# Second mixture's results weighted on ScalarE and added into two sums in DRAM by the scatter

**Profiler page.** One profiled execution on the slowest core, in us unless ns is written; L12 is line 12 of the kernel. 1 busy time (PEld: TensorE's weight loads), 2 busy tenths in 40 slices (PEclk: granted clock), 3 DMA queues, 4 the chain that ended last, 5 costly groups with the idle time before them and its releaser, 6 DMA issues.

```text
span 743.0 us, 13250 instructions
## 1 busy us (share of the span) xinstructions
PE 563.8 (76%) x3440; PEld 490.9 (66%) x3440; DVE 491.7 (66%) x1663; ACT 309.7 (42%) x720; POOL 310.8 (42%) x384
## 2 busy tenths in 40 slices
PE   3777897667878851689763799999599999999700
PEld 2545674456778750478652578888499999999600
DVE  4599886847545427977676788767455656555358
ACT  2677764122445430254421445444245454545300
POOL 3335345572355564531345787300024545454500
PEclk9899996569999985699975789999699999999955
DMA  7435301122564425400013356422234444444277
GB/s 248 168 129 180 118 1 45 51 103 82 163 197 146 146 100 201 157 1 2 30 58 112 128 168 221 132 64 68 60 90 135 131 132 129 131 131 133 78 305 274
DMA packets 57782, 91.97 MB, mean 124 GB/s; under 512 B 9328, under 2 KB 39984, under 8 KB 57712
## 3 DMA queue, kind: packets, MB, share of 16 engines
q1 hardware_dynamic: 46960, 61.35, 26.6%
q0 software_dynamic: 10752, 29.77, 10.5%
HBM read 54.90 MB, written 36.18 MB: 123 GB/s over the span
## 4 chain that ended last, share of the span: by engine, by line
PE 50%; DVE 26%; issue 6%; DMA 6%; ACT 5%; POOL 3%; SPq 2%; DVEq 0%; ACTq 0%; POOLq 0%
DVE x L1351 5%; PE pair_bank L1457 5%; PE gu_bank L1457 5%; PE gu_bank L1458 5%; PE gu_bank L1459 5%; PE pair_bank L1458 4%; PE pair_bank L1459 4%; PE bank L1733 3%; PE bank L1457 3%; PE bank L1458 3%; PE bank L1459 3%; DMA xs<-x_rows 2%; POOL rstd L579 2%; DVE bn L926 2%; DVE xn L945 2%
## 5 line engine op out<-in xcount | busy, mean ns | idle before, releaser
L631 POOL DMA_INDIRECT y_rows<-ysb,dst x128 | 122.8, 959 | 218.4 <-ACT ysb L803 194.9
L608 POOL DMA_INDIRECT x_rows<-xn,xidx x96 | 101.8, 1060 | 27.5 <-issue 27.2
L579 POOL TENSOR_TENSOR rstd<-ve,mhalf 128x1 f32<-128x1 f32 x64 | 34.9, 552 | 141.7 <-DVE ve L938 141.6
L1304 DVE TENSOR_TENSOR sT_lo<-bank,sT_hi 128x512 fp32r<-128x512 f32 (+1 forms) x64 | 37.9, 592 | 80.9 <-ACT sT_hi L810 80.7
L1457 PE MATMUL gu_bank<-w,sx_hi 128*128 x256 | 85.0, 332 | 2.6 <-DVE sx_lo L1287 1.7
L1458 PE MATMUL gu_bank<-w,sx_hi 128*128 x256 | 79.3, 310 | 0.0
L1459 PE MATMUL gu_bank<-w,sx_lo 128*128 x256 | 79.3, 310 | 0.0
L803 ACT ACTIVATE ysb<-pair_bank 128x512 f32<-128x512 f32 x64 | 38.2, 598 | 64.0 <-PE pair_bank L1788 37.0
L796 ACT ACTIVATE sgs<-gu_bank 128x352 f32<-128x352 f32 (+1 forms) x64 | 27.8, 434 | 71.7 <-PE gu_bank L1459 70.8
L1351 DVE SCALAR_TENSOR_TENSOR x<-yg,wj,x 128x256 f32<-128x256 f32 x96 | 42.1, 512 | 22.8 <-DMA yg<-y_rows 22.8
L1457 PE MATMUL pair_bank<-w,sT_hi 128*128 x128 | 41.3, 323 | 13.8 <-issue 8.0
(11 more groups left out here) (278 smaller groups left out, 1721.4 us busy)
## 6 DMA issues: line engine op xcount, KB each, us to landing
xs<-x_rows SPq DMA_DIRECT2D x128, 132.0 KB
yg<-y_rows SPq DMA_DIRECT2D x24, 512.0 KB, 7.6
w_raw<-ffn_w SPq DMA_DIRECT2D x17, 384.0 KB, 3.6
raw<-ffn_w SPq DMA_DIRECT2D x22, 256.0 KB, 2.8
x_rows<-zeros SPq DMA_DIRECT2D x2, 2112.0 KB, 13.2
sh_raw<-ffn_w SPq DMA_DIRECT2D x6, 384.0 KB, 6.1
x<-x_in SPq DMA_DIRECT2D x4, 512.0 KB, 7.8
y_rows<-ysb,dst POOLq DMA_INDIRECT x128
```

Source lines behind the costliest of these rows:

```text
L579: pool.tensor_tensor(rstd[:, b:b + 1], ve[:, b:b + 1], mhalf[:, 0:1], ALU.pow)\
L608: pool.indirect_dma_start(x_rows[n], bass.IndirectOffsetOnAxis(ap=xidx[n][:, b, j:j + 1], axis=0), xn[n][:, b, :], None).then_inc(sent_ok[ ...
L631: pool.indirect_dma_start(y_rows[n], bass.IndirectOffsetOnAxis(ap=dst[:, s:s + 1], axis=0), ysb[n][:, i % 2, j * D:j * D + D], None).then_ ...
```

**Starting point.**

| what | value |
|---|---|
| device time, median of 3 runs | 744.26 us (741.51 to 748.68) |
| the profiled execution: time, and its span | 744.77 us, 743.0 us |
| PE, DVE busy | 563.8 us (76%), 491.7 us (66%) |
| ACT, POOL busy | 309.7 us (42%), 310.8 us (42%) |
| chain that ended last, by engine | PE 50%, DVE 26%, issue 6%, DMA 6%, ACT 5% |
| DMA | 91.97 MB, mean 124 GB/s |

**Task.**

```python
x = x + tanh(g_xattn[0]) * _L0_xattn_ref(_layernorm(x), ctx_2048, ...)
x = x + tanh(g_ffn[0])   * _L0_ffn_ref(_layernorm(x), ...)
x = x + tanh(g_xattn[1]) * _L1_xattn_ref(_layernorm(x), ...)
x = x + tanh(g_ffn[1])   * _L1_ffn_ref(_layernorm(x), ...)

def _L1_ffn_ref(x, gate_w, expert_gate_up, expert_down, shared_gate_up, shared_down, shared_gate_vec):
    topk_w, topk_idx = top_k(softmax(x @ gate_w.T), 4)
    topk_w = topk_w / topk_w.sum(-1, keepdims=True)
    combine = (one_hot(topk_idx, 16) * topk_w[..., None]).sum(1)
    shared = silu_mul(x @ shared_gate_up.T) @ shared_down.T * sigmoid(x @ shared_gate_vec.T)
    acc = 0
    for e in range(16):
        acc += (silu_mul(x @ expert_gate_up[e].T) @ expert_down[e].T) * combine[:, e:e+1]
    return shared + acc
```

**Patch.** In the second mixture each row now carries, beside the four experts, the four weights and its token's number (12 further values in place of 8). VectorE picks out of these the row's weight, row_w, and its destination, the token's row or, for an unused row, one of 128 rows ahead of them. ScalarE multiplies with row_w while it copies the result out of PSUM, in two halves. GpSimd scatters with addition into two sums in DRAM: the pair's first slot into y_sum[0], its second into y_sum[1]. A scatter waits until the one before into the same sum has landed. y_sum[1] and the first 128 rows of y_sum[0] are set to zero early in the kernel; the other rows of y_sum[0] are filled from x after the shared expert. At the end SyncE loads the two sums, the first into x itself, and VectorE adds the second.

```diff
@@ sync
+            sp.dma_start(y_sum[0][0:P, :], zeros[:, 0:D]).then_inc(sum_ok, 16)
+            sp.dma_start(y_sum[1].rearrange("(t p) d -> p t d", p=P),
+                         zeros[:, 0:D].unsqueeze(1).to_broadcast([P, NB + 1, D])).then_inc(sum_ok, 16)
...
             for i in range(3):
                 load_rows(1, i, first[i])
+            sp.wait_ge(shr["x"], SH_STEPS[0] + SH_STEPS[1] // 2)
+            sp.dma_start(sums_of(0, 0, NB), x[:]).then_inc(sum_ok, 16)
             for i in range(3, PAIRS[1]):
                 load_pair(1, i)
 
-            sp.wait_ge(spa["y"], PAIR0[1] + PAIRS[1])
-            for i in range(2):
-                sp.wait_ge(y_st[i], 16 * (PAIRS[0] + PAIRS[1]))
+            for j in range(2):
+                sp.wait_ge(y_st[j], 16 * (PAIRS[0] + PAIRS[1]))
+            for i in range(NB // 2):
+                sp.dma_start(x[:, 2 * i:2 * i + 2, :], sums_of(0, 2 * i, 2)).then_inc(yg1_ok[i], 16)
+                sp.dma_start(odd_sum[:, 2 * i:2 * i + 2, :], sums_of(1, 2 * i, 2)).then_inc(yg1_ok[i], 16)
             for b in range(NB):
-                sp.dma_start(yg[1][:, b:b + 1, :, :].rearrange("p b k d -> p b (k d)"),
-                             token_rows(1, b, 1)).then_inc(yg1_ok[b // 2], 16)
-            for b in range(NB):
-                sp.wait_ge(mixed, NB + b // 2 * 2 + 2)
+                sp.wait_ge(mixed, NB + b // 2 + 1)
                 sp.dma_start(out[b], x[:, b, :]).then_inc(out_ok, 16)
@@ gpsimd
+            def rows_added(i):
+                g = PAIR0[1] + i
                 pool.wait_ge(spa["dest"], g + 1)
                 pool.wait_ge(spa["y_sb"], g + 1)
+                if i == 0:
+                    pool.wait_ge(sum_ok, 16 * 3)
                 for j in range(2):
                     s = 2 * i + j
-                    pool.indirect_dma_start(y_rows[n], bass.IndirectOffsetOnAxis(ap=dst[:, s:s + 1], axis=0),
-                                            ysb[n][:, i % 2, j * D:j * D + D], None).then_inc(y_st[i % 2], 16)
+                    if i >= 1:
+                        pool.wait_ge(y_st[j], 16 * g)
+                    pool.indirect_dma_start(y_sum[j], bass.IndirectOffsetOnAxis(ap=dst[:, s:s + 1], axis=0),
+                                            ysb[1][:, i % 2, j * D:j * D + D], None, compute_op=ALU.add)\
+                        .then_inc(y_st[j], 16)
@@ scalar, rows_out, second mixture
-                if i >= 2:
-                    act.wait_ge(y_st[i % 2], 32 * (g // 2))
-                act.activation(ysb[n][:, i % 2, :], bank[6 + i % 2], ACT.Copy).then_inc(spa["y_sb"], 1)
+                act.wait_ge(spa["dest"], g + 1)
+                for j in range(2):
+                    if i >= 2:
+                        act.wait_ge(y_st[j], 16 * (g - 1))
+                    s = 2 * i + j
+                    last = act.activation(ysb[1][:, i % 2, j * D:j * D + D], bank[6 + i % 2][:, j * D:j * D + D],
+                                          ACT.Copy, scale=row_w[:, s:s + 1])
+                last.then_inc(spa["y_sb"], 1)
@@ vector
+            def weight_match(n, i):
+                settle(marks["match", n, i])
+                mark(dve.tensor_tensor(hit_w[:, i % 2, :, :], hit[:, i % 2, :, :],
+                                       xs[1][:, (PAIR0[1] + i) % 3, :, D + 4:D + 8], ALU.mult), ("weighed", i))
+                mark(dve.tensor_reduce(hit1[:, i % 2, :], hit[:, i % 2, :, :], AX_X, ALU.max), ("valid", i))
+
+            def weight_pick(n, i):
+                settle(marks["weighed", i])
+                mark(dve.tensor_reduce(row_w[:, 2 * i:2 * i + 2], hit_w[:, i % 2, :, :], AX_X, ALU.add), ("row_w", i))
+                settle(marks["valid", i])
+                mark(dve.tensor_tensor(hit1[:, i % 2, :], hit1[:, i % 2, :], xs[1][:, (PAIR0[1] + i) % 3, :, D + 8],
+                                       ALU.mult), ("token", i))
+
+            def token_out(n, i):
+                settle(marks["token", i])
+                dve.tensor_scalar(dst[:, 2 * i:2 * i + 2], hit1[:, i % 2, :], p_col[:, 0:1], None, ALU.max)\
+                    .then_inc(spa["dest"], 1)
+
-            pairs(1, (0, rows_low), (0, dest_match), (1, rows_hidden), (0, dest_value), (2, turned_low),
-                  (0, dest_pick), (0, dest_out))
+            pairs(1, (0, rows_low), (0, dest_match), (1, rows_hidden), (0, weight_match), (2, turned_low),
+                  (0, weight_pick), (0, token_out))
             for i in range(NB // 2):
-                mix(1, i, lambda: dve.wait_ge(yg1_ok[i], 32))
+                dve.wait_ge(yg1_ok[i], 32)
+                both = x[:, 2 * i:2 * i + 2, :]
+                dve.tensor_tensor(both, both, odd_sum[:, 2 * i:2 * i + 2, :], ALU.add).then_inc(mixed, 1)
```

More of the change, by code:

```diff
@@ L31 @@
 ROWS = NB * P
-META = 8
-DX = D + META
+DX = (D + 8, D + 12)
 S_OF = (48, 80)
@@ L98, in gated_blocks @@
         xidx = [sb(f"xidx{n}", [P, NB, TOPK[n]], I32) for n in range(2)]
-        wj = [sb(f"wj{n}", [P, NB, TOPK[n]]) for n in range(2)]
+        wj = sb("wj", [P, NB, TOPK[0]])
         wsh = sb("wsh", [P, NB])
@@ L138, in gated_blocks @@
         XT0, XN0, CTX, SCR, ODD = 118, 150, 166.5, 174.5, 195.5
-        XT1, XN1 = 120, 103.5
+        XT1, XN1 = 120, 103.25
         xT_hi = [at("xT_hi0", XT0, [P, NBLK, DC, BLK], F32R), at("xT_hi1", XT1, [P, NBLK, 2, DC, BLK], F32R)]
         xT_lo0 = at("xT_lo0", XT0 + 16, [P, NBLK, DC, BLK], F32R)
-        xn = [at("xn0", XN0, [P, NB, DX]), at("xn1", XN1, [P, NB, DX])]
+        xn = [at("xn0", XN0, [P, NB, DX[0]]), at("xn1", XN1, [P, NB, DX[1]])]
         ctx_a = at("ctx_a", CTX, [P, NB // 2, D])
@@ L145, in gated_blocks @@
         w0_raw = [at(f"w0_raw{i}", XT0 + 24 + 4.0625 * i, [P, WT]) for i in range(2)]
-        zeros = at("zeros", XT0 + 27, [P, DX])
+        zeros = at("zeros", XT0 + 27, [P, DX[1]])
         iot = at("iot", XT0, [P, P])
@@ L204, in gated_blocks @@
         prT = [part(f"prT{i}", P, 40)[:, :] for i in range(2)]
-        yg = [at("yg0", 40, [P, 4, TOPK[0], D]), at("yg1", WREG, [P, NB, TOPK[1], D])]
+        yg0 = at("yg0", 40, [P, 4, TOPK[0], D])
+        odd_sum = at("odd_sum", WREG, [P, NB, D])
         sh_h = [at("sh_h0", SCR, [P, 2, BLK]), at("sh_h1", 176, [P, 2, BLK])]
@@ L229, in gated_blocks @@
         XS = (CTX, 152)
-        xs = [at(f"xs{n}", XS[n], [P, 3, 2, DX]) for n in range(2)]
-        tab_kb = (CTX + 6.25, 101)
+        xs = [at(f"xs{n}", XS[n], [P, 3, 2, DX[n]]) for n in range(2)]
+        tab_kb = (CTX + 6.25, 100.75)
         t_s, t_ge, t_oh, t_at = [[at(f"{v}{n}", tab_kb[n] + 4 * S_OF[n] * i / KB, [NE, S_OF[n]]) for n in range(2)]
@@ L239, in gated_blocks @@
         sgs = [at("sgs0", XT0 + 12, [P, 2, 2, HID[0]]), at("sgs1", 176, [P, 2, 2, HID[1]])]
-        hs = [at("hs0", XT0 + 14, [P, 2, 2, HW[0]]), at("hs1", 158.25, [P, 2, 2, HW[1]])]
+        hs = [at("hs0", XT0 + 14, [P, 2, 2, HW[0]]), at("hs1", 158.5, [P, 2, 2, HW[1]])]
+        row_w = at("row_w", 162.5, [P, S_OF[1]])
+        hit_w = at("hit_w", 163, [P, 2, 2, 4])
         NH = (2 * P, 4 * P)
@@ L243, in gated_blocks @@
         sT_lo = [at("sT_lo0", XT0 + 18, [P, 2, NH[0]], F32R), at("sT_lo1", 184, [P, 2, NH[1]], F32R)]
-        x_rows = [nc.dram_tensor(f"x_rows{n}", (NE * ROWS, DX), F32, kind="Internal").ap() for n in range(2)]
-        y_rows = [nc.dram_tensor(f"y_rows{n}", (S_OF[n] * P + ROWS * TOPK[n], D), F32, kind="Internal").ap()
-                  for n in range(2)]
+        x_rows = [nc.dram_tensor(f"x_rows{n}", (NE * ROWS, DX[n]), F32, kind="Internal").ap() for n in range(2)]
+        y_rows = nc.dram_tensor("y_rows", (S_OF[0] * P + ROWS * TOPK[0], D), F32, kind="Internal").ap()
+        y_sum = [nc.dram_tensor(f"y_sum{j}", (P + ROWS, D), F32, kind="Internal").ap() for j in range(2)]
         bank01 = [ctx.enter_context(nc.psum_tensor(f"bank{i}", [P, BLK], F32)) for i in range(2)]
@@ L273, in gated_blocks @@
         zero_ok, meta_ok = sem("zero_ok"), sem("meta_ok")
+        sum_ok = sem("sum_ok")
         xs_ok = [sem(f"xs_ok{i}") for i in range(3)]
@@ L390, in region_free @@
                 eng.wait_ge(shws["lo"], SH_TILES[1])
-            if b > 101 and a < 103.5:
+            if b > 100.75 and a < 103.25:
                 eng.wait_ge(tab["ready"], 2)
@@ L449, in _ @@
                 sp.dma_start(x_rows[n].rearrange("(e r) d -> r e d", e=NE)[0:P, :, :],
-                             zeros[:].unsqueeze(1).to_broadcast([P, NE, DX])).then_inc(zero_ok, 16)
+                             zeros[:, 0:DX[n]].unsqueeze(1).to_broadcast([P, NE, DX[n]])).then_inc(zero_ok, 16)
             sp.dma_start(qkb[:], qk_b).then_inc(later_ok, 16)
+            sp.dma_start(y_sum[0][0:P, :], zeros[:, 0:D]).then_inc(sum_ok, 16)
+            sp.dma_start(y_sum[1].rearrange("(t p) d -> p t d", p=P),
+                         zeros[:, 0:D].unsqueeze(1).to_broadcast([P, NB + 1, D])).then_inc(sum_ok, 16)
             def rows_of_pair(i):
@@ L466, in load_pair, with token_rows, sums_of @@
                 load_rows(n, i, rows_of_pair(i))
```

(85 more changed lines are left out.)

**Predicted.** The prediction took TensorE to bound the pair loop (0) and the end to hang on the transfer-heavy tail: minus 11.5 us, plus 1 for late landings, plus 1 for storing x, zeroing 0; minus 9.5, about 735 us, range 727 to 760.

**Effect.** Slower: a run takes 2.8% more time than it did.

The changed kernel takes 767.08 us (median of 5 runs, 762.33 to 769.98); the kernel before 747.09 us in 5 runs (741.51 to 748.68; two were added to the three above). The ratio is 1.0278, 95% interval 1.0225 to 1.0331: slower by 2.8%. The profiled execution is the fastest of the five, 762.33 us; its span is 760.5 us.

What follows compares the result with a forecast made beforehand.

Steps and rivals of the forecast that it cites:

- a later landing of the last additions: End of the pair loop: the last accumulating scatters land later than plain ones, which took 2.44 us; plus 1 us.
- The step that failed: Second mixture's pair loop: added VectorE and ScalarE work fits half idle engines; stays at about 4.1 us a pair.
- The rival: Pair loop: an accumulating scatter takes 4.7 us with its wait, 0.6 us a pair, plus 24 us, near 759; slower 0.29.
- The tail: After the last scatter: 6.3 MB at the same rate take 22.5 us with 2 us to start; minus 11.5 us.
- The start: Near 528 us: the store of x into the first sum may hold back the fourth pair's rows; plus 1 us.

**Why the prediction was wrong.**

The prediction was 735 us, in a range of 727 to 760; the kernel took 767.08 us. The prediction summed a tail shortened by 11.5 us, 1 us for a later landing of the last additions, 1 us for storing x into the first sum, and nothing for the pair loop.

**The step that failed: the pair loop was said to stay at its pace, since the added work fits into half idle engines.** The added work does fit: with the addition alone taken out of the scatter, and all the extra operations of VectorE and ScalarE and all waits left in, TensorE was busy 129.77 of 130 us and the kernel took 737.81 us, 0.9903 of the kernel before. What does not fit is a dependence that the change makes between one pair and the next. A scatter that adds to a sum waits until the previous one into the same sum has landed. In the chain of waits of the changed kernel that is, from the eighth pair on, all there is: 3.7 to 5.1 us for a scatter to land and 0.75 us to start the next, 4.83 us a pair on average (546.13 to 734.40 us between the first scatters of the first and of the last pair, over 39), where the loop bound by TensorE took 4.06 (547.35 to 705.67 us). From the first scatter to the last the loop took 190.12 us in place of 159.59: 30.5 us, for a term put at nothing.

**Main cause, shown.** It is the wait for the previous addition into the same sum, together with the time that an addition takes to land. With the addition turned into a plain store and the wait kept, the loop fell from 190.12 to 162.73 us. With the addition kept and four sums in place of two, so that the wait reaches two pairs back (only two of them are loaded at the end), it fell to 167.26 us and the kernel took 742.34 us in place of 767.08, although GpSimd's issues of 1.55 us, the two-deep buffer and the landings (4.0 us, median) were still there and the DMA engines were busier than with two sums (a share of 0.76 in place of 0.71). Either change frees the loop of most of its loss, so the loss needs both the wait and the late landing.

**The rival was named, and undersized.** The prediction gave as the way to the other side that an addition might need 4.7 us with its wait, 0.6 us a pair, 24 us in all, and set "slower" at 0.29. The mechanism is that one; it measured 0.77 us a pair, 30.5 us in all. The 4.7 us had no source, and that it came so near the measured 4.83 is luck. The prediction's own numbers would not have given it: a plain scatter's 2.44 us and the 1 us added for an adding one make 3.44; with the 0.75 us between a landing and the next issue, which only the changed kernel shows, that is 4.2 us, just above TensorE's 4.06 and worth some 5 us in 40 pairs. The rest is size. With no row loads beside it, the last adding scatter landed after 3.83 us, 1.39 us later than the plain one and not 1; its issue on GpSimd alone is 0.59 us longer (1.55 for 0.96 us). These 3.83 us run until SyncE's first load of a sum; the landing itself took 3.76. With 0.75 that is 4.5 us a pair, near the shortest periods of the loop (4.46 us).

**What the prediction did not have: the DMA engines are shared.** Landings reached 5.12 us in the loop. With the row loads of the later pairs cut to 48 bytes a row, the longest landing was 4.24 us and the loop took 181.11 us in place of 190.12. So about 9 of the 30.5 us come from row loads beside the additions. The packets from 560 to 690 us show how much heavier an addition is: the queue of the scatters before, then the same queue and that of the row loads after (packets, MB, share of the same 16 engines):

```profile
q0 software_dynamic: 3052, 8.38, 16.4%
```

```profile
q0 software_dynamic: 7744, 7.05, 48.4%
q1 hardware_dynamic: 7776, 7.41, 21.4%
```

For the scatters that is 341 us of engine time for 64 plain ones, 5.3 us each, and 1007 us for 54 adding ones, 18.6 us each, at the same 131 KB: 48 packets a scatter became 143. It seems to work the other way too: with four sums three row loads in the chain took 4.0 to 4.5 us, against a median of 2.2 with the scatter that stores, and the loop there is still 7.7 us longer than before.

**The tail was right within 1.3 us.** From the last scatter's issue to the end it took 24.25 us in place of 36.06, 11.8 us less, with the later landing included; forecast were 10.5. Loads of 4.2 MB and stores of 2.1 MB ran at 315 GB/s, against 308 before for 10.5 MB, and VectorE's eight additions took 0.69 us each.

**The start was undersized.** From the first load of a pair to the first scatter it took 2.3 us more in place of 1. All kernels with the store of x into the sum show it (+2.1 to +3.7 us). The reason given, that the store holds back the fourth pair's rows, is not what happened: the store ran from 523.48 us for 7.1 us, and the fourth pair's rows were asked for only at 532.99. Of the 2.3 us, 1.35 lie ahead of TensorE's first turn of a pair. That turn started 2.88 us after the operation of VectorE that stands before it in the chain, in place of 1.53 before, while that store was running; in all the kernels with the store it was 2.69 to 2.88 us, and none of the operations added to a pair had run yet. What held TensorE there, and where the other 0.9 us come from, stays open.

Why the wait cannot just be dropped is told by the Trainium skill, DMA: Bandwidth & Descriptors, section Rules for kernel authors: an accumulating DMA reads its destination and writes it later, and a write that lands in between is lost, so one waits for the earlier DMA's semaphore. No run here shows the loss. The same page of the Trainium skill, in the section Anatomy of one DMA — SWDGE (gpsimd) path, puts most of a transfer's fixed cost into the confirmation that its last byte has landed. The runs agree so far that the bytes are the smaller part: halving them shortened the last landing only from 3.83 to 3.40 us. Which part the confirmation has, no run here shows.

**What to carry to other kernels.**

A scatter that adds makes a chain of DMA round trips out of transfers that were independent. Price it like a dependence from one pass of the loop to the next: issue, landing, restart of the issuing queue, and what other transfers on the same engines add, against the period of the engine that sets the pace; here 3.76 us (issue and landing) + 0.75 us against 4.06 decided it before any row load stood in the way. If that is too long, more sums shorten the chain (four sums gave back 22.9 us of the loop, though the two further sums would have to be loaded at the end, which was not tried). That engines are half idle says nothing about such a chain.

**What the runs showed of the hardware.**

- An indirect scatter of 128 rows of 1 KB takes GpSimd 0.96 us to issue when it stores and 1.55 us when it adds, and the 1.55 us stay when only half of each row is added.
- The storing scatter showed 48 packets, the adding one 143, and 5.3 against 18.6 us of DMA engine time (sum over 16 engines) for the same bytes; with four sums it was 16.5 us. With half rows it was 33.0% of 16 engines over 130 us for 58 scatters, 11.8 us each.
- After a landing, GpSimd's next scatter started 0.75 us later (0.02, 0.04 and 0.69 us in the chain), in 34 of the 35 such steps of the chain; once it was 1.49 us.
- GpSimd's own work, 1.85 us from one issue to the next, is not what sets the pair's period of 4.83 us: it is busy 83.61 of 130 us, and with four sums single pairs took 3.70 us, two such issues.
